# Packing the attention operands with six DMAs a pass instead of eighteen, from a queries' scratch that holds zeros between the heads

## The chip, the cores and the metric

The kernel runs on the 8 cores of one Trainium2 chip. Each core takes 4 of the 32 batches and holds all weights; the cores exchange nothing. The metric is device microseconds of the slowest core, as the median of several executions.

## What is computed

Two layers, each a gated cross attention followed by a gated feed-forward block, on x of 32 x 100 x 128 with a context of 32 x 1444 x 96:

```
x = x + tanh(g_xattn[0]) * attention0(layernorm(x), ctx)     # 16 heads of 8, 100 queries, 1444 keys
x = x + tanh(g_ffn[0])   * expert_attention(layernorm(x))    # 16 experts gate q, k, v and o
x = x + tanh(g_xattn[1]) * attention1(layernorm(x), ctx)
x = x + tanh(g_ffn[1])   * swiglu_experts(layernorm(x))      # 8 experts, two chosen, and a shared one
```

The change is in how the two attentions bring their queries and keys into the form in which TensorE multiplies them.

## The kernel before

**Passes and steps.** A pass is the attention of one layer for one batch, so a core runs 8 passes, j = 0 to 7. The program goes in steps, from -2 to 8. In step s the scores of pass s are computed (`main`), the maxima of pass s+1 are found (`coming`), and queries and keys of pass s+2 are projected and split (`prep`); the two feed-forward blocks lie between. A step has 48 units. Which small piece of work stands at which unit is a table (`OTHERS`, `_slot_users`), and every engine's program is written out in that order and synchronised by semaphores. The order on an engine is therefore fixed: an instruction that waits holds up all that stand behind it on its engine.

**What the packing does.** A score is a float32 product made of bfloat16 parts: a key is k0 + k1 + k2, a query q0 + q1 + q2, and six of the nine products are summed. One matmul does it for two heads at once: `Kp` has 96 partitions (6 terms x 2 heads x 8 dimensions) and 1444 keys for each of 8 pairs of heads; `Qp` has the same 96 partitions, and each partition is nonzero only in the 100 columns of its own head, zero in those of the other head of its pair. Three more partitions (96 to 98, `ROWS:ROWS + SH`) hold ones in `Kp` and the negated maximum of each query in `Qp`, so that the product comes out with the maximum subtracted.

The parts are made with (head in pair, dimension, pair) along the partitions, so they have to change partitions. They go through DRAM: `write_queries` writes the three parts of the queries, `qs`, to `qscr`, `write_keys` those of the keys, `ks`, to `kscr`, and `pack` reads them back into `Qp` and `Kp`. Each term of the sum is packed by DMAs of its own: for the queries 12 DMAs of 8 partitions (6 terms x 2 heads), for the keys 6 DMAs of 16 partitions. The zeros in `Qp` come from one memset at the start and are never overwritten.

**The maxima.** `shift_rows` waits for the maxima (semaphore `m_split`, set by VectorE at line 739), writes them to `mscr`, waits for that, and reads them into the three rows of `Qp`.

All these DMAs are issued by SyncE, in this order in step s (lines 490 to 497): `pack(s+1)`, `shift_rows(s+1)`, `write_queries(s+2)`, `write_keys(s+2)`. TensorE's first score of pass j waits for all DMAs of `pack(j)` (`pack_in`) and for `shift_rows(j)` (`shift_in`), lines 1030 to 1032.

**The start.** The program begins with a block of its own: SyncE issues the loads, GpSimd and VectorE set constants. All engines meet at its end (line 396) before the second block, with the steps, begins.

Of the kernel before, what the change touches and what calls it, by code (L numbers as in the profile page):

```python
# [22 lines left out]
NQ, D = 100, 128  # L23
NK, DC = 1444, 96
H = 16
HD = D // H
TOK = B * NQ
P = 128
# [9 lines left out]
PAIRS = H // 2  # L38
NK_ROW = NK + 4

TERMS = [0, 0, 0, 1, 1, 2]
QTERMS = [0, 1, 2, 0, 1, 0]
ROWS = len(TERMS) * 2 * HD
SH = 3
QUADS = H // 4
QW = 4 * NQ
# [11 lines left out]
MT = -(-MROWS // P)  # L58
MPAD = MT * P
MAXES = MT * NTH  # L60
EARLY = 12


# [151 lines left out]
def cols(n, width):  # L215
    return slice(n * width, (n + 1) * width)
# [86 lines left out]
def pipeline(nc, env, ap, moe_w):  # L303
# [13 lines left out]
    with st:  # L317
# [52 lines left out]
        space_free, raw_in, wdn_in = sem("space_free"), sem("raw_in"), env["wdn_in"]  # L370
        w_first, w_first_low = sem("w_first"), sem("w_first_low")

        PACKS = 16 * (2 * len(QTERMS) + len(TERMS))

        def slot_of(step, kind, i=0):
            return slots[slot_number(step, kind, i)]
# [13 lines left out]
                             "gates_ok", "init"))  # L390

        ones_bf, ones_ok, ones_in = kr.bitcast(BF16)[0:SH, 0:NK], sem("ones_ok"), sem("ones_in")
        ones, ssq, desc_i = xsT[:, 0:P], env["ssq"], env["desc_i"]
        sim_r, sim_t, sim_bits = sb("sim_r", [D, FE]), sb("sim_t", [D, FE]), sb("sim_bits", [D, FE], mybir.dt.int32)
        W_LOADS = 16 * 3
        with nc.Block() as block:  # L396
            @block.sync
            def _(sp):
                sp.dma_start(wkv_sb[:], ap["wkv"]).then_inc(w_in, 16)
                sp.dma_start(ctx_sb[:, 0, :], ap["ctxT"][0:DC, :]).then_inc(ctx_in[0], 16)  # L400
                sp.dma_start(x_sb[:].rearrange("q (b d) -> q b d", b=B), ap["x"].rearrange("b q d -> q b d")).then_inc(x_in, 16)
                sp.dma_start(columns[:], ap["columns"]).then_inc(w_in, 16)
                sp.dma_start(wqo_sb[:], ap["wqo"]).then_inc(w_in, 16)
                sp.dma_start(rows[:], ap["rows"].partition_broadcast(P)).then_inc(rows_in, 16)
                sp.wait_ge(ones_ok, 1)
                sp.dma_start(Kp[ROWS:ROWS + SH].rearrange("p b g n -> p (b g) n"),
                             ones_bf.unsqueeze(1).to_broadcast([SH, 2 * PAIRS, NK])).then_inc(ones_in, 16)
                sp.dma_start(ctx_sb[:, 1, :], ap["ctxT"][cols(1, DC), :]).then_inc(ctx_in[1], 16)
                sp.dma_start(env["f0_w"], ap["f0_w"]).then_inc(experts_in, 16)
                for b in range(2, B):  # L410
                    sp.dma_start(ctx_sb[:, b, :], ap["ctxT"][cols(b, DC), :]).then_inc(ctx_in[b], 16)

            @block.gpsimd
            def _(pool):
                nc.gpsimd.memset(ident[:], 0.0).then_inc(ident_ok, 1)
                nc.gpsimd.memset(causal[:], 0.0).then_inc(ident_ok, 1)
                nc.gpsimd.iota(desc_i[:], [[-1, FE]], base=FE, channel_multiplier=0).then_inc(desc_ok, 1)
                pool.wait_ge(ident_ok, 2)
                nc.gpsimd.affine_select(out=ident[:], in_=ident[:], compare_op=ALU.not_equal, fill=1.0, base=0,
                                        pattern=[[-1, P]], channel_multiplier=1).then_inc(const_ok, 1)  # L420

                nc.gpsimd.affine_select(out=causal[:], in_=causal[:], compare_op=ALU.is_ge, fill=-1e30, base=0,
                                        pattern=[[-1, NQ]], channel_multiplier=1).then_inc(const_ok, 1)
                nc.gpsimd.memset(V[:, :, :, :, HD:HD + 1].rearrange("p b t h o -> p (b t h o)"), 1.0).then_inc(const_ok, 1)

            @block.vector
            def _(dve):
                nc.vector.memset(ones_bf, 1.0).then_inc(ones_ok, 1)
                nc.vector.memset(ones, 1.0).then_inc(init, 1)
                nc.vector.memset(Qp[:], 0.0).then_inc(init, 1)  # L430
                nc.vector.memset(Qm[:, :, MROWS:MPAD], 0.0).then_inc(init, 1)
                dve.wait_ge(desc_ok, 1)
                nc.vector.tensor_copy(desc_f[:], desc_i[:]).then_inc(init, 1)
                nc.vector.tensor_copy(desc_r[:], desc_i[:, 0:E]).then_inc(init, 1)

        with nc.Block() as block:
            @block.sync
            def _(sp):
                def pack(j):

                    nb = j % 2
                    if j >= 2:
                        sp.wait_ge(scored, UNITS * (j - 1))
                    sp.wait_ge(q_out, 16 * (j + 1))
                    for t, part in enumerate(QTERMS):
                        for hh in range(2):
                            r = (2 * t + hh) * HD
                            dst = Qp[r:r + HD, nb, 0:MROWS].rearrange("d (g a c) -> d g a c", g=PAIRS, a=2)
                            src = qscr[nb, part, hh * 64:(hh + 1) * 64, :].rearrange("(d g) c -> d g c", g=PAIRS)
                            sp.dma_start(dst[:, :, hh, :], src).then_inc(pack_in[nb], 16)  # L450
                    sp.wait_ge(k_out, 16 * (j + 1))
                    for t, part in enumerate(TERMS):
                        r = 2 * t * HD
                        sp.dma_start(Kp[r:r + 2 * HD, nb, :, :],
                                     kscr[nb, part, :, 0:NK].rearrange("(r g) n -> r g n", g=PAIRS)).then_inc(pack_in[nb], 16)

                def write_keys(j):
                    if j >= 2:
                        sp.wait_ge(pack_in[j % 2], PACKS * (j // 2))
                    sp.wait_ge(k_split, NTH * (j + 1))  # L460
                    sp.dma_start(kscr[j % 2, :, :, 0:NK].rearrange("t p n -> p t n"), ks[:]).then_inc(k_out, 16)

                def write_queries(j):
                    if j >= 2:
                        sp.wait_ge(pack_in[j % 2], PACKS * (j // 2))
                    sp.wait_ge(q_split, j + 1)
                    sp.dma_start(qscr[j % 2].rearrange("t p c -> p t c"), qs[:]).then_inc(q_out, 16)

                def shift_rows(j):
                    nb = j % 2  # L470
                    if j >= 2:
                        sp.wait_ge(shift_in[nb], 16 * (j // 2))
                    sp.wait_ge(m_split, j + 1)
                    sp.dma_start(mscr[nb].rearrange("t (m p) -> m t p", p=P), mT[:]).then_inc(m_out, 16)
                    sp.wait_ge(m_out, 16 * (j + 1))
                    sp.dma_start(Qp[ROWS:ROWS + SH, nb, :], mscr[nb]).then_inc(shift_in[nb], 16)

                def prefetch(step):

                    sgu, sdn, wgu, wdn = moe_w  # L480
                    if step == 6:
                        sp.wait_ge(space_free, 1)
                        for dst, src in ((env["sgu_raw"], sgu), (env["sdn"], sdn),
                                         (env["wgu_raw"], wgu.rearrange("e d f -> d e f"))):
                            sp.dma_start(dst, src).then_inc(raw_in, 16)
                    if step == 7:
                        sp.wait_ge(k_out, 16 * PASSES)
                        sp.dma_start(env["wdn"], wdn.rearrange("e (a f) c -> f e a c", a=FC)).then_inc(wdn_in, 16)

                for step in STEPS:  # L490
                    if coming(step) is not None:
                        pack(coming(step))
                        shift_rows(coming(step))
                    if prep(step) is not None:
                        write_queries(prep(step))
                        write_keys(prep(step))
                    prefetch(step)
# [161 lines left out]
            def _(dve):  # L659
# [81 lines left out]
                def queries(step):  # L741

                    j = prep(step)
                    wait_full(dve, step, "Q")
                    if j >= 1:
                        dve.wait_ge(qm_ok, j)
                        dve.wait_ge(q_out, 16 * j)
                    now_read(nc.vector.tensor_scalar(q32[:], slot_of(step, "Q")[:, 0:NQ], bq_sb[:, j // B:j // B + 1],  # L748
                                                     HD ** -0.5, ALU.add, ALU.mult), step, "Q")

# [560 lines left out]
def build(nc, ap, out):  # L1311
    st = ExitStack()
    with st:
# [18 lines left out]
        for name, size in sizes.items():  # L1332
# [11 lines left out]
        env |= {"k32": key_space[:, 0:NK], "kr": key_space[:, NK:2 * NK],  # L1344
                "ks": key_space[:, 2 * NK:2 * NK + parts32].bitcast(BF16)[:, 0:3 * NK].rearrange("p (t n) -> p t n", t=3),
                "wdn": key_space[:, 0:E * FC * D].rearrange("p (e a d) -> p e a d", e=E, a=FC)}
        env["scr"] = (nc.dram_tensor("kscr", (2, 3, P, NK_ROW), BF16).ap(), nc.dram_tensor("qscr", (2, 3, P, NQ), BF16).ap(),
                      nc.dram_tensor("mscr", (2, SH, MPAD), BF16).ap())

        keys = env["k_r"][:].rearrange("p b n -> p (b n)")  # L1350
# [57 lines left out]
```

## Time and profile before

| | |
|---|---|
| median of 3 runs | 547.47 us (545.54 to 548.53) |
| the profiled execution's own time | 544.8 us |
| its span, from the first to the last instruction of the slowest core | 543.0 us |
| spans of the 8 cores | 532.8 to 543.0 us |
| TensorE busy | 442.6 us, 82% of the span |
| VectorE, ScalarE, GpSimd busy | 347.8, 302.8, 151.3 us |
| moved by DMA | 41.63 MB in 25129 packets |

The profile is of core 7, the slowest. An engine's busy time is the time in which it has an instruction in execution; SyncE (SP) does no arithmetic, its instructions are the issues of DMAs. The share of DMA is the mean busy share of 16 DMA engines.

### The profile page before, as it was taken

The page shows a single profiled execution, that of the slowest core. Times are in us where ns is not written, and L with a number is a line of the kernel's source. Part 1 is how long each engine was busy: PE and PEld are TensorE (multiplying, and loading weights), DVE is VectorE, ACT ScalarE, POOL GpSimd, SP SyncE. Part 2 cuts the span into 40 slices and gives each one's busy share as a digit, 9 for nine tenths or more (in the row PEclk, how much of TensorE's full clock was granted, in tenths as well). Part 3 has the DMA queues.
Part 4 walks back from the last instruction along what each step waited for, and adds up shares of the span by engine and source line. Part 5 has one row for each costly group of instructions (what it writes and reads, how often), then busy time and mean ns, then how long its engine had stood idle before and what let it go on. Part 6 is the DMA issues. An engine that isn't in the chain of part 4 may idle for free. (4 is left out here: it accounts for less than half of the span.)

```text
span 543.0 us, 13871 instructions; the slowest of 8 cores (532.8 to 543.0 us)
## 1 busy us (share of the span) xinstructions
PE 442.6 (82%) x5222; PEld 327.1 (60%) x5222; DVE 347.8 (64%) x980; ACT 302.8 (56%) x692; POOL 151.3 (28%) x127
## 2 busy tenths in 40 slices
PE   1594389798889887988799979979995788499996
PEld 0362257565667666856576757666673556368774
DVE  3898276568873878385946795567872322587663
ACT  0352285485764676455566665647883859255331
POOL 1727260225231604070504340342000022045410
PEclk9996597797989998998899999989997969699999
DMA  8839749139425902490039403850376780000000
GB/s 168 235 93 115 111 76 117 16 102 117 52 92 70 106 3 81 67 117 7 2 101 118 51 2 97 108 63 2 98 93 80 226 258 2 0 2 1 1 0 17
DMA packets 25129, 41.63 MB, mean 77 GB/s; under 512 B 11807, under 2 KB 12863, under 8 KB 24935
## 3 DMA queue, kind: packets, MB, share of 16 engines
q1 hardware_dynamic: 25063, 40.73, 43.8%
q8 instruction: 43, 0.70, 0.6%
q14 instruction: 23, 0.19, 0.2%
HBM read 30.82 MB, written 9.77 MB: 75 GB/s over the span
## 5 line engine op out<-in xcount | busy, mean ns | idle before, releaser
L631 ACT ACTIVATE probs<-scores 128x400 f32<-128x400 f32 (+1 forms) x384 | 177.8, 507 | 106.7 <-PE scores L1037 105.6
L957 PE MATMUL slot<-k_r,Qm 128*128 128x480 f32 (+1 forms) x312 | 142.6, 494 | 10.7 <-DVE k_r L701 4.7
L1037 PE MATMUL scores<-Qp,Kp 99*128 99x200 bf16 (+1 forms) x768 | 127.2, 266 | 13.8 <-DMA Qp<-mscr 8.6
L717 DVE TENSOR_REDUCE mx<-slot 128x1 f32<-128x484 f32 x104 | 68.4, 658 | 77.6 <-PE slot L957 77.2
L1051 PE MATMUL o_ps<-probs,V 128*9 128x100 f32 (+1 forms) x3072 | 93.1, 264 | 16.1 <-issue 16.1
L1037 PEld LDWEIGHTS scores<-Qp,Kp 99*128 99x128 bf16 (+1 forms) x768 | 62.4, 107 | 61.4 <-issue 32.3
L1051 PEld LDWEIGHTS o_ps<-probs,V 128*9 128x9 f32 (+1 forms) x3072 | 66.7, 95 | 36.4 <-issue 25.0
L957 PEld LDWEIGHTS slot<-k_r,Qm 128*128 128x128 f32 x312 | 62.6, 208 | 23.5 <-DVE mx L721 9.7
L611 ACT ACTIVATE over<-slot 128x480 f32<-128x480 f32 x104 | 60.1, 578 | 21.5 <-PE slot L957 21.4
L721 DVE CUSTOM_DVE_ANT_0 over<-slot,over 128x480 f32<-128x480 f32 x104 | 67.7, 651 | 5.6 <-PE slot L957 5.4
L506 POOL TENSOR_TENSOR key_space<-key_space 128x480 f32<-128x480 f32 (+1 forms) x24 | 26.6, 1109 | 127.0 <-DVE key_space L705 127.0
L519 POOL TENSOR_TENSOR Qm<-q,columns 128x1600 fp32r<-128x1600 f32 x8 | 23.0, 2872 | 120.6 <-DVE q L748 120.6
L946 PE MATMUL slot<-ctx,wkv 96*128 96x480 f32 (+1 forms) x48 | 25.8, 625 | 10.9 <-PEq L396 10.9
L951 PE MATMUL slot<-wkv,ctx 96*128 96x128 f32 (+1 forms) x192 | 32.2, 294 | 2.2 <-DVE mx L717 2.2
L951 PEld LDWEIGHTS slot<-wkv,ctx 96*128 96x128 f32 (+1 forms) x192 | 29.7, 202 | 5.0 <-DVE mx L717 3.1
L1201 ACT ACTIVATE silu<-clip 128x400 f32<-128x400 f32 x33 | 17.7, 536 | 24.9 <-DVE clip L1248 24.8
L573 ACT ACTIVATE V<-slot 128x256 f32<-128x256 f32 (+1 forms) x48 | 18.9, 394 | 20.6 <-PE slot L951 20.5
L511 POOL TENSOR_TENSOR key_space<-key_space 128x480 bf16<-128x480 f32 (+1 forms) x24 | 28.7, 1196 | 1.9
L508 POOL TENSOR_TENSOR key_space<-key_space 128x480 bf16<-128x480 f32 (+1 forms) x24 | 27.1, 1131 | 0.0
L1166 PE MATMUL y_ps<-hT,key_space 128*128 128x400 f32 x64 | 27.0, 508 | 0.0
L1261 DVE TENSOR_TENSOR hT<-silu,up_ps 128x400 f32<-128x400 f32 x29 | 16.5, 568 | 9.5 <-PE up_ps L1082 9.4
L566 ACT ACTIVATE key_space<-slot,columns 128x480 f32<-128x480 f32 (+1 forms) x24 | 15.8, 661 | 10.2 <-PE slot L946 10.0
(227 smaller groups left out, 609.9 us busy)
## 6 DMA issues: line engine op xcount, KB each, us to landing
Kp<-kscr SPq DMA_DIRECT2D x48, 361.0 KB
kscr<-key_space SPq DMA_DIRECT2D x8, 1083.0 KB, 5.6
expert_space<-in_f_wgu SPq DMA_DIRECT2D x1, 4096.0 KB, 17.4
ctx<-in_ctxT SPq DMA_DIRECT2D x4, 541.5 KB, 15.7
expert_space<-in_f_w SPq DMA_DIRECT2D x1, 2048.0 KB, 20.5
Qp<-qscr SPq DMA_DIRECT2D x96, 12.5 KB
qscr<-qs SPq DMA_DIRECT2D x8, 75.0 KB, 2.7
rows<-in_rows SPq DMA_DIRECT2D x1, 266.0 KB, 8.8
```

Of the source, the lines that this page charges most:

```text
L506: nc.gpsimd.tensor_tensor(kr[:, third], k32[:, third], ks[:, 0, third], ALU.subtract).then_inc(k_res, 1)
L508: nc.gpsimd.tensor_tensor(ks[:, 1, third], k32[:, third], ks[:, 0, third], ALU.subtract).then_inc(k_res, 1)
L511: nc.gpsimd.tensor_tensor(ks[:, 2, third], kr[:, third], ks[:, 1, third], ALU.subtract).then_inc(k_split, 1)
L611: done = nc.scalar.activation(over[:, (MT * j + tile) % 2, :], src[:, 0:NPAIR], ACT.Relu)
L631: nc.scalar.activation(probs[0:w, n % NP_], scores[0:w, n % NE, 0:QW], ACT.Exp).then_inc(exped, 1)
L717: now_read(nc.vector.tensor_reduce(mx[:, 0, i:i + 1], src[:, 0:CUT[1]], AX.X, ALU.max), step, kind, n)
L721: now_read(nc.vector.tensor_tensor_reduce(more, src[:, 0:NPAIR], more, 1.0, -3.0e38, ALU.add, ALU.max, mx[:, 1, i:i + 1]), step, kind, n)
L951: last = nc.tensor.matmul(slot[0:KW[t], c:c + D], ctx_sb[:, j % B, KS[t]:KS[t] + KW[t]], wv_sb[:, j // B, :], start=True, stop=True)
L957: last = nc.tensor.matmul(slot[:, 0:CUT[part + 1] - CUT[part]], rounded(Qm[:, j % 2, cols(i // NTH, P)]), rounded(k_r[:, j % 2, CUT[part]: ...
L1037: last = nc.tensor.matmul(scores[0:KW[n], unit % NE, cols(a, 2 * NQ)], Kp[0:ROWS + SH, nb, g, KS[n]:KS[n] + KW[n]], Qp[0:ROWS + SH, nb, co ...
L1051: last = nc.tensor.matmul(o_ps[32 * a:32 * a + HD + 1, cols(q, NQ)], V[0:KW[n], j % 2, n, 4 * q + a, :], probs[0:KW[n], unit % NP_, cols(a ...
L1166: nc.tensor.matmul(y_ps[:, 0:TOK], sdn if e == E else wdn[:, e, c, :], hT[:, k % NB, :], start=(k == 0), stop=(k == NC - 1)).then_inc(down ...
```

## The change

The terms are put in another order: part 0 of the queries stands in three of the six terms, part 1 in two, part 2 in one, and the terms are now sorted by the part of the queries. Rows 0 to 47 of `Qp` hold q0 three times, rows 48 to 79 q1 twice, rows 80 to 95 q2 once; beside them `Kp` holds k0, k1, k2, then k0, k1, then k0. So one DMA over 48, one over 32 and one over 16 partitions pack each operand. For the keys the source is a run of consecutive rows of `kscr`; for the queries it is 16 rows of `qscr` that are read three times, twice and once (`to_broadcast`).

`qscr` is now laid out as `Qp` is, with rows of 1600 elements for 8 pairs x 2 heads x 100 queries, in which the 100 columns of a row's own head are written and the others have to be zero. The zeros are copied once, by a new DMA of 96 rows from the cleared `Qp` at the end of the first block. `write_queries` needs two DMAs, one for each head of the pairs, and before the first one SyncE waits for the zeros. A read of the queries brings the zeros too: 96 rows of 3200 bytes instead of 768 pieces of 200 bytes.

```
-TERMS = [0, 0, 0, 1, 1, 2]
-QTERMS = [0, 1, 2, 0, 1, 0]
+PARTS = 3
+PARTS_AT = [(2 * HD * sum(PARTS - m for m in range(n)), PARTS - n) for n in range(PARTS)]
...
                 for b in range(2, B):
                     sp.dma_start(ctx_sb[:, b, :], ap["ctxT"][cols(b, DC), :]).then_inc(ctx_in[b], 16)
+                sp.wait_ge(init, 2)
+                sp.dma_start(qscr.rearrange("b t r c -> (b t r) c"), Qp[0:ROWS, 0, 0:MROWS]).then_inc(q_clear, 16)
...
-                    sp.wait_ge(q_out, 16 * (j + 1))
-                    for t, part in enumerate(QTERMS):
-                        for hh in range(2):
-                            r = (2 * t + hh) * HD
-                            dst = Qp[r:r + HD, nb, 0:MROWS].rearrange("d (g a c) -> d g a c", g=PAIRS, a=2)
-                            src = qscr[nb, part, hh * 64:(hh + 1) * 64, :].rearrange("(d g) c -> d g c", g=PAIRS)
-                            sp.dma_start(dst[:, :, hh, :], src).then_inc(pack_in[nb], 16)
+                    sp.wait_ge(q_out, 32 * (j + 1))
+                    for q_part, (r, count) in enumerate(PARTS_AT):
+                        dst = Qp[r:r + count * 2 * HD, nb, 0:MROWS]
+                        src = qscr[nb, q_part].unsqueeze(0).to_broadcast([count, 2 * HD, MROWS])
+                        sp.dma_start(dst, src).then_inc(pack_in[nb], 16)
                     sp.wait_ge(k_out, 16 * (j + 1))
-                    for t, part in enumerate(TERMS):
-                        r = 2 * t * HD
-                        sp.dma_start(Kp[r:r + 2 * HD, nb, :, :],
-                                     kscr[nb, part, :, 0:NK].rearrange("(r g) n -> r g n", g=PAIRS)).then_inc(pack_in[nb], 16)
+                    for r, count in PARTS_AT:
+                        src = kscr[nb, 0:count, :, 0:NK].rearrange("t (r g) n -> (t r) g n", g=PAIRS)
+                        sp.dma_start(Kp[r:r + count * 2 * HD, nb, :, :], src).then_inc(pack_in[nb], 16)
...
-                    sp.dma_start(qscr[j % 2].rearrange("t p c -> p t c"), qs[:]).then_inc(q_out, 16)
+                    if j == 0:
+                        sp.wait_ge(q_clear, 16)
+                    for hh in range(2):
+                        dst = qscr[j % 2, :, hh * HD:(hh + 1) * HD].rearrange("t d (g a c) -> a (d g) t c", g=PAIRS, a=2)
+                        sp.dma_start(dst[hh], qs[hh * (P // 2):(hh + 1) * (P // 2)]).then_inc(q_out, 16)
```

SyncE's rows from the end of the first block through the writes, the packing and the shift of pass 0, before the change; a name is destination<-source with the shape of the destination, and in brackets stand the semaphores that the row waits for:

```order
L411 DMA ctx<-in_ctxT 96x1444 x2
L396 UNCONDITIONAL_BRANCH
L437 UNCONDITIONAL_BRANCH [waits barrier_Pool_Activation_PE_DVE_SP_release]
L467 DMA qscr<-qs 128x3x100 [waits q_split]
L461 DMA kscr<-key_space 128x3x1444 [waits k_split]
L450 DMA Qp<-qscr 8x8x100 [waits q_out]
L450 DMA Qp<-qscr 8x8x100 x11
L454 DMA Kp<-kscr 16x8x1444 [waits k_out]
L454 DMA Kp<-kscr 16x8x1444 x5
L474 DMA mscr<-mT 13x3x128 [waits m_split]
```

The same stretch of SyncE after the change:

```order
L416 DMA qscr<-Qp 96x1600 [waits init]
L399 UNCONDITIONAL_BRANCH
L442 UNCONDITIONAL_BRANCH [waits barrier_Pool_Activation_PE_DVE_SP_release]
L473 DMA qscr<-qs 64x3x100 [waits q_clear,q_split]
L473 DMA qscr<-qs 64x3x100
L463 DMA kscr<-key_space 128x3x1444 [waits k_split]
L453 DMA Qp<-qscr 48x1x1600 [waits q_out]
L453 DMA Qp<-qscr 32x1x1600
L453 DMA Qp<-qscr 16x1600
L457 DMA Kp<-kscr 48x8x1444 [waits k_out]
L457 DMA Kp<-kscr 32x8x1444
L457 DMA Kp<-kscr 16x8x1444
```

One issue has come in behind the last context loads and ahead of the meeting of the engines, one more ahead of the keys' write; between the keys' write and the shift 18 issues have become 6. The order of the kinds is as before, and no other engine's rows are moved.

## Rows read from the trace of the kernel before

**Rows 1.** The page's second part: busy tenths in 40 slices of the span.

```profile
PE   1594389798889887988799979979995788499996
DMA  8839749139425902490039403850376780000000
```

**Rows 2.** Waits of TensorE: for what; us in total, times, longest.

```profile
PE scores L1037 <- DMA Qp<-mscr: 8.6, 1, 8.6
```

**Rows 3.** Timeline of TensorE around the first score: start, us, what, count [idle before <-releaser].

```profile
53.48 3.35 PE L957 MATMUL slot<-k_r,Qm 128*128 128x480 f32 x7 [0.45 <-DVE mx L717]
65.42 0.49 PE L1037 MATMUL scores<-Qp,Kp 99*128 99x200 bf16 x2 [8.59 <-DMA Qp<-mscr]
```

**Rows 4.** Timeline of SyncE: pass 0 from its keys' write on, and the shift of pass 1.

```profile
30.35 0.38 SPq L461 DMA_DIRECT2D kscr<-key_space  x1
30.78 9.13 SPq L450 DMA_DIRECT2D Qp<-qscr  x12
39.95 4.93 SPq L454 DMA_DIRECT2D Kp<-kscr  x6
52.88 0.35 SPq L474 DMA_DIRECT2D mscr<-mT  x1
62.51 0.25 SPq L476 DMA_DIRECT2D Qp<-mscr  x1
...
107.15 0.34 SPq L474 DMA_DIRECT2D mscr<-mT  x1
108.68 0.25 SPq L476 DMA_DIRECT2D Qp<-mscr  x1
```

**Rows 5.** Core 7 by stretches: busy us (x instructions) of each engine, PEclk, DMA share, GB/s.

```profile
20.00:22.00 2.00, 0.00 (x0) 0.00 (x0) 1.97 (x3) 0.00 (x0) 1.92 (x3) 1.00 1.03 218
...
26.00:28.00 2.00, 2.00 (x8) 1.49 (x8) 1.94 (x6) 1.31 (x4) 2.00 (x2) 1.00 0.07 25
...
31.00:35.00 4.00, 3.09 (x16) 2.08 (x16) 3.78 (x13) 1.60 (x4) 0.00 (x0) 1.00 0.94 275
...
42.50:60.50 18.00, 7.29 (x18) 4.30 (x18) 14.29 (x30) 2.91 (x6) 12.57 (x10) 0.56 1.05 119
```

**Rows 6.** Waits of SyncE, as in rows 2.

```profile
SPq L476 <- DMA mscr<-mT: 18.1, 8, 9.3
SPq L461 <- POOL key_space L511: 7.9, 1, 7.9
```

**Rows 7.** SyncE's issues in the first block, and VectorE's first instruction of the second.

```profile
3.62 0.95 SPq L406 DMA_DIRECT2D Kp<-key_space  x1
...
6.64 3.68 SPq L411 DMA_DIRECT2D ctx<-in_ctxT  x2
...
10.81 0.29 DVE L263 BATCH_NORM_STATS2 stat<-x_sb 100x6 f32<-100x128 f32 x1 [6.34 <-PEq L396]
```

**Rows 8.** Timeline of TensorE and SyncE on core 4, the second slowest (span 542.9 us).

```profile
53.67 3.35 PE L957 MATMUL slot<-k_r,Qm 128*128 128x480 f32 x7 [0.44 <-DVE mx L717]
63.46 0.49 PE L1037 MATMUL scores<-Qp,Kp 99*128 99x200 bf16 x2 [6.44 <-DMA Qp<-mscr]
...
53.07 0.35 SPq L474 DMA_DIRECT2D mscr<-mT  x1
61.78 0.25 SPq L476 DMA_DIRECT2D Qp<-mscr  x1
```

**Rows 9.** The keys' write to kscr, 8 of them: from issue to landing.

```profile
DMA to landing us min/median/max: 5.1/5.6/7.5
```

**Rows 10.** TensorE's clock around the first scores, as in rows 5.

```profile
65.40:68.90 3.50, 3.48 (x15) 2.32 (x16) 1.33 (x3) 2.50 (x6) 0.00 (x0) 0.53 1.00 213
```

**Rows 11.** SyncE in step 6, which packs the last pass.

```profile
395.81 4.81 SPq L454 DMA_DIRECT2D Kp<-kscr  x6
...
420.35 0.35 SPq L474 DMA_DIRECT2D mscr<-mT  x1
```

More of the change, by code:

```diff
@@ L39 @@
 NK_ROW = NK + 4
-TERMS = [0, 0, 0, 1, 1, 2]
-QTERMS = [0, 1, 2, 0, 1, 0]
-ROWS = len(TERMS) * 2 * HD
+PARTS = 3
+ROWS = PARTS * (PARTS + 1) // 2 * 2 * HD
 SH = 3
@@ L371, in pipeline @@
         w_first, w_first_low = sem("w_first"), sem("w_first_low")
-        PACKS = 16 * (2 * len(QTERMS) + len(TERMS))
+        PACKS = 16 * 2 * PARTS
         def slot_of(step, kind, i=0):
@@ L392, in pipeline @@
         ones_bf, ones_ok, ones_in = kr.bitcast(BF16)[0:SH, 0:NK], sem("ones_ok"), sem("ones_in")
+        q_clear = sem("q_clear")
         ones, ssq, desc_i = xsT[:, 0:P], env["ssq"], env["desc_i"]
@@ L746, in queries @@
                         dve.wait_ge(qm_ok, j)
-                        dve.wait_ge(q_out, 16 * j)
+                        dve.wait_ge(q_out, 32 * j)
                     now_read(nc.vector.tensor_scalar(q32[:], slot_of(step, "Q")[:, 0:NQ], bq_sb[:, j // B:j // B + 1],
@@ L1346, in build @@
                 "wdn": key_space[:, 0:E * FC * D].rearrange("p (e a d) -> p e a d", e=E, a=FC)}
-        env["scr"] = (nc.dram_tensor("kscr", (2, 3, P, NK_ROW), BF16).ap(), nc.dram_tensor("qscr", (2, 3, P, NQ), BF16).ap(),
+        env["scr"] = (nc.dram_tensor("kscr", (2, 3, P, NK_ROW), BF16).ap(), nc.dram_tensor("qscr", (2, PARTS, 2 * HD, MROWS), BF16).ap(),
                       nc.dram_tensor("mscr", (2, SH, MPAD), BF16).ap())
```

## The prediction

> **What bounds the kernel now.** I read the slices first. TensorE is busy in nearly all of the span; the two places where it is not, while DMA is busiest, lie in the first eighth: slices 4 and 5 (41 to 68 us) have digits 4 and 3 for PE and 9 and 7 for DMA [rows 1]. Later the digits of DMA go up and down between 0 and 9, and PE does not follow them. Then TensorE's waits: among them is a single one that a DMA ends, of 8.6 us [rows 2]. The timeline shows it: TensorE ends its maxima products at 53.48 + 3.35 = 56.83 and starts the first score at 65.42, when `Qp<-mscr` has landed [rows 3].
>
> SyncE's timeline says why the shift was late. It issued `mscr<-mT` at 52.88 and could issue `Qp<-mscr` only at 62.51 [rows 4]; of its eight waits there (18.1 us) this one took 9.3, so the other seven took 1.26 us each [rows 6]. The small write stood in the DMA engines' queues behind the keys' packing, which kept them full: DMA share 1.05 at only 119 GB/s from 42.5 to 60.5 us [rows 5]. So at the start the packing of pass 0 bounds the kernel, by what it delays. In later passes it does not: in step 6 the last packing DMA is issued by 400.6, and if the keys take 18 us as at the start, and begin 2.5 us after their first issue (42.5 - 39.95 there), they are in at 395.8 + 20.5 = 416.3, ahead of the shift of 420.35 [rows 4, 5, 11]. The other passes leave more room. Everything the change can give lies in the first 65 us.
>
> **Issue time on SyncE.** 12 issues of 9.13 us in all and 6 of 4.93 go [rows 4]. Three key issues at 4.93/6 = 0.82 are 2.5 us. A query DMA whose source repeats has its nearest row in `Kp<-key_space`, whose source also repeats, at 0.95; the present ones take 9.13/12 = 0.76 [rows 4, 7]. I take 3 x 0.85 = 2.6 us. But the 6.5 us that this frees on the queries are not all gained, since the keys' packing also waits for the keys' write. That was issued at 30.35; its landing takes 5.6 us as a median, 7.5 at most [rows 4, 9], so the first key DMA can go at 36.8 to 38.7 instead of 39.95 (as before the shift below).
>
> **What the zeros cost.** SyncE issues one more DMA before the engines meet, and the second block begins right behind SyncE's last issue (6.64 + 3.68 = 10.32; VectorE, idle for 6.34 us, starts at 10.81) [rows 7]. So this issue is on the path of all that follows. The two loads just ahead of it took 1.84 us each; the short issues of rows 4 take 0.25 to 0.38. I take 0.8, ends 0.4 and 1.9. The wait for `init` costs nothing: VectorE had finished the first block 6.34 us before the second began. The wait for the zeros ahead of the first query write is covered: behind that write SyncE sat 7.9 us, until 30.35, for the split keys [rows 4, 6]. The zeros are 307 kB behind loads that end near 26 us (DMA share 0.07 in the two us after it [rows 5]), about 1.5 us at 218 GB/s and 2 us of landing, so the two query writes go at some 29.5 us, in front of the keys' write at 31.2. Were the zeros later than that, each us would delay the keys' write and nothing else. In later passes a second query write of some 0.4 us stands ahead of the keys' write; nothing there waits closely for it.
>
> **The keys' transfer.** Bytes and pieces are the same: 6 x 361 KB, 2.22 MB in pieces of 2888 bytes, 48 for each of 16 engines if they share alike. What changes is that a DMA reaches 48 or 32 partitions instead of 16. The trace has three rows to hold against each other: 16 partitions, 119 GB/s with full queues; a context load into 96 partitions, 218; the keys' write out of 128 partitions, with the same 2888-byte pieces, 275 [rows 5]. So the engines and the piece size are not the limit, and the rate grows with the partitions in reach. Ends: 119 (18.6 us, no gain) and 275 (8.1 us). For 48 and 32 partitions I take the middle of the nearest two, 168 GB/s, 13.2 us. From the first issue at 36.8 + 0.8 = 37.6 and the 2.5 us to full load, the keys are in at 40.1 + 13.2 = 53.3.
>
> On the same rows the Trainium skill, "SBUF — State Buffer", section "Door 1: The DMA port swizzle", says that the rate depends on how many of 16 memory ports the partitions reach: 0 to 15 reach four (104 GB/s measured there), 0 to 63 eight (196). The trace's 119 GB/s for 16 partitions agrees with the first figure within a sixth. By the second the keys would take an estimated 11.3 us and be in at 51.4: the shift would be free on core 4 as well as on core 7 with 2 us to spare, and the first rival below would fall.
>
> **The queries' transfer.** 96 rows of 3200 bytes replace 768 pieces of 200: 307 kB instead of 154. At 275 GB/s that is 1.1 us spread over 16 engines, in the time in which SyncE waits for the keys' write: nothing. If few engines carry it, it is more; that is the second rival.
>
> **The sum.** Core 7: all up to the shift comes 0.8 later. `mscr<-mT` goes at 53.7, just when the keys are in. From its issue to that of `Qp<-mscr` an empty queue takes 1.53 us, as in pass 1 [rows 4], then 65.42 - 62.51 = 2.9 to the first score, which makes 58.1; TensorE's products end at 57.6. First score at 58.1 instead of 65.42: 7.3 us gained. Core 4 had less to lose: its products end at 57.02, its wait was 6.44 [rows 8]. With 0.8 they end at 57.8, and the shift lands at 53.07 + 0.8 + 1.53 + 1.68 = 57.1, so it gains 63.46 - 57.8 = 5.7. Its span of 542.9 becomes 537.2, core 7's 543.0 becomes 535.7: the slowest core gains 543.0 - 537.2 = 5.8.
>
> The clock adds a little. TensorE worked its first 3.5 us after the wait at 0.53 of full clock, nearly at the lower of its two levels, 1.2 and 2.4 GHz [rows 10]. Without the pause before them these products may come at the higher level sooner; at most 3.5 x 0.47 = 1.6 us, at least nothing. I take 0.5. So 5.8 + 0.5 = 6.3 us: the profiled execution's 544.8 becomes 538.5, and the median of the runs, 2.7 us above it, 547.5 - 6.3 = **541.2 us**.
>
> **Rivals.** *First: the keys' packing is no faster.* If what limits it is the reading of 2888-byte rows and not the partitions, 18.6 us remain, from 40.1 to 58.7, against 60.5 now. The shift then comes 1.8 us sooner on both cores, with the 0.8 already in it: 545.7. For it speaks that no row shows 48 partitions; against it that the keys' write moves the same pieces at more than twice the rate [rows 5].
>
> *Second, the slower side: the repeated queries sit on a few engines.* If a source read three times is dealt out by its repetition, the first DMA runs on 3 engines and the second on 2, and two engines carry 16 + 16 + 1 = 33 of the 96 rows, 106 kB. At the rate of the keys' write (275/16 = 17 GB/s an engine) that is 6.2 us from about 36.5, when the keys' write is through, until 42.7: these two start on the keys 2.6 us late, the keys are in at 55.9 and 2.2 of the gain go on core 7 and 1.4 on core 4. That is inside my range. At the rate of the present packing (119/16 = 7.4) it is 14.3 us, and with the keys as now, the two engines end at 36.5 + 14.3 + 18.6 = 69.4 instead of 60.5: 9 us slower, 556.5. It decides from the point at which the last engine ends past 60.5: a two-engine tail of over 7 us beyond the forecast's 53.3. One engine alone writing rows of its own partitions has little to be slowed by, which speaks against the higher price.
> The Trainium skill, "DMA: Bandwidth & Descriptors", section "Rules for kernel authors", states this dealing out: a leading dimension of c copies confines a DMA to at most c engines. No row of the trace before shows engines one by one.
>
> *Third: the time is given back.* The spans of the cores differ by 10 us with their mean clock, and a start without the pause could bring a low stretch elsewhere; half of the gain would leave 544.5.
>
> **How the numbers follow.** My forecast has 0.68, with its own range of 538 (full gain on the slowest core, 1.6 us of clock, 0.4 us for the zeros) to 544 (keys in at 56). The first rival has 0.14, the second at its higher price 0.07, the third 0.11. A measurement of this kernel can tell some 0.5%, 2.7 us, from no change. Faster, under 544.7: the forecast, and half of the third, with a little of the first: 0.76. Same: 0.17. Slower: the second, 0.07. The range for 8 in 10 reaches from 537.5 to the first rival and the rounding above it, 547.
>
> **What would show it.** The first score starts near 58 us and TensorE's wait for `Qp<-mscr` is gone or under 1 us; `mscr<-mT` to `Qp<-mscr` takes 1.5 us in pass 0 as in the others. The DMA rate during the keys' packing is 150 to 220 GB/s instead of 119. The second block begins 0.4 to 1.9 us later. From pass 1 on nothing moves but by a constant. I am wrong if the packing stays near 119 GB/s, if the DMA share falls to a few engines' worth with the packing still under way at 54 us, or if the first score comes early and the span does not follow.

## The result: 3.6% faster, three times the gain that was forecast

The changed kernel takes 526.5 us (524.6 to 527.3, 4 runs), the kernel before beside it 546.5: a ratio of 0.9642, 95% interval 0.9607 to 0.9677. The forecast was 541.2 with a range down to 537.5. So 20 us were gained where 6 were expected.

The profile after is of core 0 (span 522.7 us, the execution's own time 524.6); the others span 516.6 to 522.7. Its slices, TensorE and DMA:

```profile
PE   1594879898799979989798979998989787699996
DMA  8959674275049103930175006900771940000000
```

Against [rows 1], slices 4 and 5 of PE have risen from 4 and 3 to 4 and 8 (of the digits further on, slice 31, 407 to 421 us of the kernel before, rises from 5 to 9; the others differ by a tenth or two, both ways). TensorE's waits after, those that a DMA or no event ends (us in total, times, longest):

```profile
PE slot L963 <- issue: 1.9, 1, 1.9
PE scores L1043 <- DMA Qp<-mscr: 1.8, 1, 1.8
PE o_ps L1057 <- issue: 1.1, 1, 1.1
```

The 8.6 us of [rows 2] have become 1.8. But the view has two rows more, and the same list of the kernel before holds one, not shown ahead, that is larger than the wait on which the forecast rests:

```profile
PE o_ps L1051 <- issue: 16.1, 6, 6.2
```

"Issue" means that the profile knows of no event the engine waited for. 8.6 + 16.1 = 24.7 us before, 1.9 + 1.8 + 1.1 = 4.8 after: the difference of 19.9 is as large as the gain, and two thirds of it lie in a row that the prediction passed over. The two profiles are of different cores, so the mean of all eight is the fairer sum: these waits fall from 23.4 to 4.9 us (those that end with issue from 15.7 to 3.4), and the spans from 538.8 to 519.6, by 19.2.

**The start, as forecast.** SyncE after, the last issue of the first block and the packing of pass 0 (start, us, what, count):

```profile
7.80 2.60 SPq L416 DMA_DIRECT2D qscr<-Qp  x1
...
38.74 1.93 SPq L457 DMA_DIRECT2D Kp<-kscr  x3
53.30 0.32 SPq L480 DMA_DIRECT2D mscr<-mT  x1
57.35 0.24 SPq L482 DMA_DIRECT2D Qp<-mscr  x1
```

TensorE at the same place (in brackets the idle time ahead and what ended it), and two stretches of core 0 (busy time and count of PE, PEld, DVE, ACT, POOL, then PEclk, DMA share, GB/s):

```profile
53.90 3.35 PE L963 MATMUL slot<-k_r,Qm 128*128 128x480 f32 x7 [0.46 <-DVE mx L723]
59.06 0.49 PE L1043 MATMUL scores<-Qp,Kp 99*128 99x200 bf16 x2 [1.82 <-DMA Qp<-mscr]
```

```profile
42.00:54.00 12.00, 4.94 (x15) 2.75 (x15) 10.82 (x20) 2.71 (x6) 9.03 (x7) 0.66 1.03 158
59.00:62.50 3.50, 3.44 (x14) 2.27 (x15) 1.33 (x3) 2.46 (x5) 0.00 (x0) 0.50 0.83 199
```

The first score starts at 59.06 instead of 65.42 [rows 3]: 6.4 us. The keys move at 158 GB/s instead of 119 [rows 5].

**What the prediction did not look at.** TensorE of the kernel before, at the end of the keys' packing of pass 1 and of pass 7:

```profile
96.11 0.36 PE L1051 MATMUL o_ps<-probs,V 128*9 128x100 f32 x8
100.05 1.19 PE L1051 MATMUL o_ps<-probs,V 128*9 128x100 f32 x24 [3.57 <-issue]
```

```profile
416.87 0.52 PE L1051 MATMUL o_ps<-probs,V 128*9 128x100 f32 x8 [6.24 <-issue]
```

The products go in groups of 32, four units of eight, and each unit waits ahead of its first product alone, for its exponentials on ScalarE (`exped`, line 1049; the first of the four at times also for `V`). At 100.05 TensorE has done 8 and stopped for 3.57 us; at 416.87 it has done 24 and stopped for 6.24. ScalarE's last exponentials ahead of these stops ended at 96.84 and 410.59, so it is not they that are waited for. The other stops over 1 us on this core are 1.26 at 192, 2.68 at 247 and 2.01 at 361 us, and they lie inside a unit, behind 17, 5 and 1 of the 32 products, where the program waits for no semaphore at all:

```profile
358.91 0.25 PE L1051 MATMUL o_ps<-probs,V 128*9 128x100 f32 x1
361.17 0.87 PE L1051 MATMUL o_ps<-probs,V 128*9 128x100 f32 x31 [2.01 <-issue]
```

That is one stop for nearly every pass, about where its keys have come in (the keys of pass 1 were issued from 75.6 to 79.9 and take some 18 us).

TensorE's program comes by DMA. The page's third part has a queue of its own for instructions (packets, MB, share of 16 engines' span), here of the kernel before, whole span, and then the queues between 78 and 95 us:

```profile
q8 instruction: 43, 0.70, 0.6%
```

```profile
DMA packets 795, 2.05 MB, mean 121 GB/s; under 512 B 87, under 2 KB 87, under 8 KB 794
## 3 DMA queue, kind: packets, MB, share of 16 engines
q1 hardware_dynamic: 794, 2.04, 104.4%
q14 instruction: 1, 0.01, 0.4%
```

0.70 MB in 43 packets are 16 kB each. The span has 2 x 5222 instructions of TensorE, 243 for each packet, and no other engine has a tenth as many; so I take q8 for TensorE's. While the keys keep every DMA engine full, from 78 to 95 us, no packet of q8 comes through (one of q14, another instruction queue, does at 93.15); one of q8 starts at 75.41 and the next at 96.82. In between TensorE goes on with what it has:

```profile
75.50:96.50 21.00, 18.34 (x243) 13.54 (x232) 15.98 (x46) 13.79 (x34) 7.25 (x7) 0.84 0.95 107
```

These are 243 + 232 = 475 instructions, about two packets; then it stands still. The packet of 96.82 takes 1.77 us, and 1.46 us after its end, at 100.05, TensorE goes on. All 50 stops of this kind on the eight cores end so: 1.2 to 2.1 us after the end of a packet of q8. Of TensorE's 432 other waits over 0.25 us, 25 do. So the stops are waits for instructions. After the change, in the packing of the same pass, from 70 to 84 us, two come through:

```profile
q1 hardware_dynamic: 746, 2.02, 97.8%
q8 instruction: 2, 0.03, 1.5%
```

The theory: the keys' packing over 16 partitions holds up two things that stand behind it in the DMA engines' queues, the small shift write at the start, as forecast, and from pass 1 on TensorE's own instructions. The rivals: that the whole gain comes from the start; that it comes from the queries, or from there being fewer DMAs; or that the stops come from something other than full queues.

The Trainium skill, "Runtime: NRT & Kernel Launch", section "Instruction fetch mechanics", says that engines get their instructions in blocks of 16 KiB, 256 at a time, over a DMA queue of their own, that TensorE holds 2048 of them, and that the fetch is mostly hidden. The trace agrees with the size of the block. With the other two it does not: at none of the 50 stops had TensorE done more than 503 instructions since the start of the packet before, and they lasted up to 7.2 us.

### The profile page after: what moved, and what is told of

Read it like the earlier page. It is cut to its first block and busy times, and to the rows that moved or that the text cites. A ratio compares the mean times of both kernels' runs of the same rounds, so it can differ in the third digit from the quotient of the medians.

```text
span 522.7 us, 13785 instructions; the slowest of 8 cores (516.6 to 522.7 us)
## 1 busy us (share of the span) xinstructions
PE 440.1 (84%) x5222; PEld 326.1 (62%) x5222; DVE 348.6 (67%) x980; ACT 303.3 (58%) x692; POOL 151.5 (29%) x127
## 5 line engine op out<-in xcount | busy, mean ns | idle before, releaser
L963 PE MATMUL slot<-k_r,Qm 128*128 128x480 f32 (+1 forms) x312 | 142.4, 494 | 10.5 <-DVE k_r L707 4.7
L1043 PE MATMUL scores<-Qp,Kp 99*128 99x200 bf16 (+1 forms) x768 | 125.7, 263 | 8.3 <-ACT probs L637 6.1
L723 DVE TENSOR_REDUCE mx<-slot 128x1 f32<-128x484 f32 x104 | 68.4, 658 | 65.2 <-PE slot L963 64.8
L1043 PEld LDWEIGHTS scores<-Qp,Kp 99*128 99x128 bf16 (+1 forms) x768 | 61.3, 106 | 55.4 <-issue 24.8
L1057 PE MATMUL o_ps<-probs,V 128*9 128x100 f32 (+1 forms) x3072 | 90.2, 261 | 1.1 <-issue 1.1
L1057 PEld LDWEIGHTS o_ps<-probs,V 128*9 128x9 f32 (+1 forms) x3072 | 65.2, 94 | 20.5 <-issue 9.6
L957 PEld LDWEIGHTS slot<-wkv,ctx 96*128 96x128 f32 (+1 forms) x192 | 28.6, 196 | 6.5 <-DVE mx L723 4.6
L572 ACT ACTIVATE key_space<-slot,columns 128x480 f32<-128x480 f32 (+1 forms) x24 | 15.8, 662 | 10.9 <-PE slot L952 10.8
```

Source lines behind the costliest of these rows:

```text
L723: now_read(nc.vector.tensor_reduce(mx[:, 0, i:i + 1], src[:, 0:CUT[1]], AX.X, ALU.max), step, kind, n)
L957: last = nc.tensor.matmul(slot[0:KW[t], c:c + D], ctx_sb[:, j % B, KS[t]:KS[t] + KW[t]], wv_sb[:, j // B, :], start=True, stop=True)
L963: last = nc.tensor.matmul(slot[:, 0:CUT[part + 1] - CUT[part]], rounded(Qm[:, j % 2, cols(i // NTH, P)]), rounded(k_r[:, j % 2, CUT[part]: ...
L1043: last = nc.tensor.matmul(scores[0:KW[n], unit % NE, cols(a, 2 * NQ)], Kp[0:ROWS + SH, nb, g, KS[n]:KS[n] + KW[n]], Qp[0:ROWS + SH, nb, co ...
L1057: last = nc.tensor.matmul(o_ps[32 * a:32 * a + HD + 1, cols(q, NQ)], V[0:KW[n], j % 2, n, 4 * q + a, :], probs[0:KW[n], unit % NP_, cols(a ...
```

## The experiments

**Keys alone.** The kernel before, with its terms in the new order and the keys packed by the three DMAs; the queries keep their 12.

```
-TERMS = [0, 0, 0, 1, 1, 2]
-QTERMS = [0, 1, 2, 0, 1, 0]
+TERMS = [0, 1, 2, 0, 1, 0]
+QTERMS = [0, 0, 0, 1, 1, 2]
+PARTS_AT = [(0, 3), (48, 2), (80, 1)]
```

> The kernel before with the keys alone packed by three DMAs (48, 32, 16 partitions); the queries keep their twelve DMAs of 200-byte pieces, and no zeros are written. Theory (the keys' packing fills the DMA queues for 18 us a pass, and TensorE's own instructions, which come by DMA, stand behind it): the first score starts near 59 us, TensorE's unexplained idle time ahead of the products with the values (16.1 us in six pieces before) falls under 4 us, and the time is about 527, as with the whole change. Rival (the queries' 768 small pieces and the 9 us of SyncE's issues are what costs): the time stays within 3 us of 546.5.

Measured 526.6 us, ratio 0.960 (0.955 to 0.965): all of the gain. TensorE's waits:

```profile
PE scores L1037 <- DMA Qp<-mscr: 5.2, 1, 5.2
PE o_ps L1051 <- issue: 4.5, 3, 3.7
```

The 16.1 us have fallen to 4.5 (2.9 to 5.8 on the eight cores, where I had written under 4) with nothing done to the queries. The first score of this core, 5, starts at 62.44 and not near 59: behind the twelve query issues the first key DMA goes at 40.53.

**Queries alone.** The changed kernel, with its keys packed by six DMAs of 16 partitions again.

```
                     for r, count in PARTS_AT:
-                        src = kscr[nb, 0:count, :, 0:NK].rearrange("t (r g) n -> (t r) g n", g=PAIRS)
-                        sp.dma_start(Kp[r:r + count * 2 * HD, nb, :, :], src).then_inc(pack_in[nb], 16)
+                        for t in range(count):
+                            q = r + 2 * t * HD
+                            sp.dma_start(Kp[q:q + 2 * HD, nb, :, :],
+                                         kscr[nb, t, :, 0:NK].rearrange("(r g) n -> r g n", g=PAIRS)).then_inc(pack_in[nb], 16)
```

> The changed kernel with its keys packed by six DMAs of 16 partitions again; queries and zeros as changed. Theory: the keys' packing takes 18 us a pass again, the idle time ahead of the products with the values comes back to 12 to 18 us, the first score starts at 62 us or later, and the time is 541 to 549. Rival (queries): 527.

Measured 544.4, ratio 0.993 (0.987 to 0.999). The stops are there:

```profile
PE scores L1045 <- DMA Qp<-mscr: 6.9, 1, 6.9
PE o_ps L1059 <- issue: 6.4, 4, 4.2
PE slot L965 <- issue: 5.2, 1, 5.2
```

The stops are shorter than the 12 to 18 us that I expected, 10.8 us on the mean core against 15.7 before, but nearly all of the gain in time is the keys'.

**Rows apart.** The kernel before with all its 18 DMAs, of the same sizes, but the 16 rows of a term lie six partitions apart, from 0 to 95, instead of side by side; the queries' rows go with them.

```
-                            r = (2 * t + hh) * HD
-                            dst = Qp[r:r + HD, nb, 0:MROWS]...
+                            r = hh * HD * len(TERMS) + t
+                            dst = Qp[r:r + HD * len(TERMS):len(TERMS), nb, 0:MROWS]...
-                        r = 2 * t * HD
-                        sp.dma_start(Kp[r:r + 2 * HD, nb, :, :],
+                        sp.dma_start(Kp[t:ROWS:len(TERMS), nb, :, :],
```

> The kernel before with its 18 DMAs, each as large as before, but the rows of one term no longer next to each other: term t has partitions t, t + 6, t + 12 and so on to t + 90, so that each key DMA of 16 partitions reaches over 96. Theory with the cause in the partitions in reach: the keys' transfer takes under 14 us a pass, the idle time ahead of the products with the values falls under 5 us, time 525 to 532. Rival (it is the number of DMAs, or their size): the transfer stays at 18 us and the time within 3 us of 546.5.

Measured 520.2 us, ratio 0.949 (0.943 to 0.954), and once more beside other kernels:

> The kernel before with rows apart once more, beside the two above on one chip: 519 to 522 us, no wait of TensorE that ends with issue over 1.5 us.

521.2 us, 0.956 (0.951 to 0.961). Core 6 in the first of these, the stretch of the keys' packing, and SyncE's shift:

```profile
42.00:51.50 9.50, 2.90 (x11) 1.76 (x10) 8.73 (x16) 1.23 (x4) 6.95 (x5) 0.69 1.01 212
```

```profile
52.97 0.34 SPq L473 DMA_DIRECT2D mscr<-mT  x1
54.32 0.25 SPq L475 DMA_DIRECT2D Qp<-mscr  x1
```

16 partitions to a DMA as before, and 212 GB/s instead of 119. The shift finds empty queues (1.35 us from issue to issue), and on TensorE of this core neither a wait for `Qp<-mscr` nor one that ends with issue is left in the view. Number and size of the DMAs are as before, so fewer or larger ones are not needed for the gain; where their partitions lie brings it. This is the fastest kernel of the study, and its edit is three lines.

**First pass only.** The queries as changed; the keys by three DMAs in pass 0 alone and by six of 16 partitions from pass 1 on.

```
                     for r, count in PARTS_AT:
+                        if j == 0:
+                            ... the one DMA of the change
+                            continue
                         for t in range(count):
                             ... one DMA of 16 partitions
```

> Queries and zeros as changed; the keys by three DMAs in pass 0 alone, by six of 16 partitions in passes 1 to 7. Theory: only the gain at the start is left, the first score near 59 us instead of 65, and the idle time ahead of the products with the values stays at 12 to 18 us: 538 to 542, which is what was predicted for the whole change. Rival (an earlier start also mends what follows, by the clock or by the order in which engines meet): under 532.

Measured 540.5, ratio 0.986 (0.981 to 0.992), a gain of 7.5 us, close to the 541.2 and 6.3 of the prediction. The stops of the later passes are left:

```profile
PE o_ps L1065 <- issue: 7.3, 6, 2.0
PE slot L971 <- issue: 5.2, 1, 5.2
PE scores L1051 <- DMA Qp<-mscr: 3.7, 1, 3.7
```

So the forecast sum was that of the start, and the other 12 us (0.986 to 0.964) come from passes 1 to 7.

**One by one.** As queries alone, but from pass 1 on SyncE waits for each key DMA before it issues the next, so that never more than one key DMA stands in the queues. It takes away the suspected cause and leaves the 16 partitions.

```
                             sp.dma_start(Kp[q:q + 2 * HD, nb, :, :], ...).then_inc(pack_in[nb], 16)
+                            sent += 16
+                            if j >= 1:
+                                sp.wait_ge(pack_in[nb], sent)
```

> As the kernel with the queries alone changed (keys by six DMAs of 16 partitions, 544.4 us), but from pass 1 on SyncE waits for each key DMA to land before it issues the next, so that the transfer is no faster, indeed longer, but never more than one key DMA stands in the queues. Theory (a block of TensorE's instructions waits for what stands in the queues ahead of it): the idle time ahead of the products with the values falls from some 15 us to under 4 us, and the time is 528 to 535. Rival (the slow transfer itself does it, however it is queued): 544 or more.

Measured 545.2, ratio 0.998 (0.9955 to 0.9999): the time was missed. Core 1, TensorE's waits and SyncE's issues for pass 1:

```profile
PE scores L1049 <- issue: 14.4, 2, 11.5
```

```profile
74.10 30.92 SPq L459 DMA_DIRECT2D Kp<-kscr  x6
```

The row of `o_ps` is gone, on all eight cores. But six transfers in turn take 30.9 us and are not done when the first scores of passes 1 and 7 are due, and those scores now wait, 2.9 and 11.5 us; SyncE, which waits for the last key DMA, issues the shift only behind it (109.82 and 420.07). On the mean core these waits are 11.1 us, the stops of queries alone were 10.8: the time that the rival named comes from another wait. A single stop in the middle passes can't be priced from this kernel, so the edit was put where there was room:

**One by one in passes 2 to 6.** The same with `if 2 <= j <= 6`.

> As the kernel in which every key DMA is waited for before the next is issued, but only for passes 2 to 6, where no first score came late; passes 1 and 7 send their six key DMAs of 16 partitions together as in the kernel before. The output is the reference's. Theory: the waits of TensorE that end with issue between 150 and 380 us (together 4 to 8 us a core with the six sent together) are gone, those of passes 1 and 7 remain, and no score waits for keys; 537 to 541 us. Rival, that sending one by one costs by itself what it saves: 544 to 547 us.

Measured 536.4 (536.1 to 536.6), ratio 0.983 (0.979 to 0.987). Between 100 and 385 us TensorE has no wait that ends with issue, on any core; queries alone had 2.9 to 8.7 us of them there, a core. In step 6, where pass 7 is packed with six DMAs at once, all eight stop as before, for 3.2 to 6.1 us; core 4, the slowest, in the list of waits:

```profile
PE slot L969 <- issue: 5.7, 1, 5.7
```

Slower transfers, which no computing engine waits for, made the kernel some 5.6 us faster than queries alone (0.993 to 0.983; the intervals just don't overlap), and the stops are 5.6 us on the mean core instead of 10.8. That is what the theory asks for, and none of the rivals gives it: no byte, no DMA and nothing at the start was changed.

**Extra copies.** Rows apart, and from pass 1 on six more DMAs behind the keys, of the same bytes and pieces, from `kscr` to another place in DRAM. It fills the queues again without touching a partition.

```
+                    if j >= 1:
+                        for t, part in enumerate(TERMS):
+                            sp.dma_start(kextra[nb, t], kscr[nb, part, :, 0:NK]).then_inc(pack_in[nb], 16)
```

> The kernel before with rows apart (520.15 us, no row of TensorE that ends with issue) and, from pass 1 on, behind the six key DMAs six more of the same bytes in the same 2888-byte pieces, which copy the parts from kscr to another place in DRAM and touch no partition; pass 0 is as it was. The output is the reference's. Theory, that a block of instructions stands behind whatever fills the queues: the queues are full for some 18 us a pass again instead of 9 to 10, and waits of TensorE that end with issue come back, above all 4 to 7 us in step 6; 526 to 536 us. Rival, that the stops come from the few partitions themselves, whose ports the blocks or TensorE's operands need: no such waits, 520 to 523 us.

Measured a ratio of 0.971 (0.964 to 0.978) beside 0.956 (0.951 to 0.961) for rows apart in the same round: slower by some 8 us. The profiled execution is the fastest of this kernel, 5.4 us behind that of rows apart (525.8 against 520.4), and its stops are 4.3 us on the mean core against 0.3. Core 4, the slowest (span 523.9 us): TensorE's wait, and DMA in slices of 1 us from 60 to 100 us:

```profile
PE o_ps L1055 <- issue: 4.1, 4, 2.7
```

```profile
DMA  9733211388899999999999999999994100000189
```

The queues are full for some 22 us of the packing of pass 1 again (before, for 18 to 19), and stops come back in step 6 on all eight cores, where rows apart have at most 1.2 us. So full queues bring the stops also when what fills them touches no partition. But the stops are 1.7 to 3.5 us and not the 4 to 7 that I wrote down; before, they were 6.2 to 7.2 on every core. In step 6 the packet that ends the stop starts 7.9 to 13.1 us behind the one before it here, against 17.0 to 18.4 before, so the instructions are held back less. The keys stand first in the queues here and move fast, so a packet of 16 kB that meets them is through sooner; that is argued, not shown.

**Both, and the zeros later.** Three kernels asked if more is to be had: the changed one with its 48 and 32 rows spread over all 96 (48 even ones, then 32 and 16 odd ones); the changed one with the zeros' DMA behind the meeting of the engines; and both edits at once.

```
-PARTS_AT = [(2 * HD * sum(PARTS - m for m in range(n)), PARTS - n) for n in range(PARTS)]
+PARTS_AT = [(slice(0, 96, 2), 3), (slice(1, 64, 2), 2), (slice(65, 96, 2), 1)]
```

> The changed kernel with its three row groups laid apart: 48 rows on the even partitions 0 to 94, 32 on the odd ones 1 to 63, 16 on the odd ones 65 to 95. Theory (partitions in reach): the keys' transfer goes from 14 us to 9 to 11 us, what is left of the waits at the first score and of the idle time goes, 518 to 522 us against 526.5. Rival (the transfer has fallen low enough to hide everywhere): 525 to 528.

> The changed kernel with the DMA of the zeros issued at the start of the second block, where SyncE waits for the queries anyway. If the issue ahead of the meeting of all engines costs what was taken for it (0.8 us, ends 0.4 and 1.9), the second block begins earlier by that and the time falls by as much: 524.6 to 526. Rival (the meeting waits for something else): no change, 526.5.

> Rows laid apart and zeros issued late, both together, the candidate for the fastest version: 517 to 521. It is to be held against the kernel before with its rows laid apart (520.15 us), which has no zeros, the short query pieces and 18 DMAs: if packing the queries by three DMAs is worth anything once the keys are fast, this one is faster by over 1 us; else it is not.

Measured 522.4 (ratio 0.956, 0.952 to 0.961), 528.9 (0.966, 0.962 to 0.971) and 523.1 (0.9575, 0.954 to 0.961). Spreading the rows brings the changed kernel to where the kernel before gets by the same means, so with quick keys the packing of the queries by three DMAs is worth nothing that can be measured. Moving the zeros gained nothing either.

## Why the prediction was wrong, by its own steps

**"Everything the change can give lies in the first 65 us": this step failed.** So did what it rests on, "In later passes it does not [bound]": passes 1 to 7 gave 12 of the 20 us (0.986 to 0.964). The check behind it was right for what it checked: keys of pass 7 in at 416.3, ahead of the shift at 420.35. But it asked only who waits for the keys, and not who waits behind them. At the start I had seen that a small write behind the packing is held up, and did not ask what else uses the same engines in the other passes. The answer stood in the list of waits that I had read, 16.1 us, nearly twice the row I built on; "among them is a single one that a DMA ends" is true of the labels and false of the waits, since packets of q8 ended those of "issue". "Later the digits of DMA go up and down, and PE does not follow them" misled as well: stops of 1 to 4 us don't show in slices of 13.6, and the one of 6.24, up to 416.87, stood there as the 5 of slice 31, with DMA at 6, and was passed over.

**The start: right in the main.** First score forecast at 58.1, seen at 59.06; gain 6.3 forecast, 7.5 measured with the keys changed in pass 0 alone (4.5 to 10.5 by its interval). By its terms it is 53.30 + 4.05 + 1.71 where the sum had 53.7 + 1.53 + 2.9: that the shift's landing and the zeros took less made up for over half of the longer middle term, which is luck.

**The keys' transfer: right, a little short.** 168 GB/s forecast, 158 measured. The keys' write landed after 7.3 us and not the median 5.6, and the first key DMA went at 38.74 instead of 37.6. So the queues were not quite empty when the shift came: 4.05 us from `mscr<-mT` to `Qp<-mscr`, against 1.53 forecast, and 1.82 of TensorE's wait are left, where under 1 us was named.

The Trainium skill, "SBUF — State Buffer", section "Door 1: The DMA port swizzle", was cited ahead with 196 GB/s for eight ports; the three DMAs got 158. By its map of the partitions, rows six apart from 0 to 95 reach 13 or 14 of the 16 ports instead of four; the 212 GB/s of rows apart against 119 agree with the direction of that.

**The issue times.** 1.93/3 = 0.64 us a key DMA and, of 1.90 for three, 0.63 a query DMA; forecast 0.82 and 0.85. The zeros' issue took 2.60 us, beyond its ends of 0.4 and 1.9. Yet the second block begins at 11.00 instead of 10.88 on TensorE, since the two context loads ahead of it took 1.83 instead of 3.68 [rows 7]: it cost 0.1 us, and to move it gained nothing.

**The clock.** 0.5 us were put down for it; TensorE's first 3.5 us behind the wait ran at 0.50 of full clock, against 0.53 [rows 10]. Nothing there. What the prediction left out is the clock behind the stops. Core 7 of the kernel before, ahead of the stop of 3.57 us and behind it:

```profile
92.00:96.40 4.40, 4.40 (x65) 3.22 (x64) 2.84 (x8) 3.92 (x12) 0.19 (x1) 1.00 1.03 113
100.00:104.00 4.00, 3.95 (x57) 2.92 (x60) 1.05 (x4) 1.80 (x4) 0.00 (x0) 0.50 0.01 4
```

TensorE works at the lower of its two levels for these 4 us. Behind the stops of 2.68, 2.01 and 6.24 us the first 3.4 to 3.8 us have 0.56, 0.64 and 0.52, behind that of 1.26 us 1.00. So a stop can cost more than its length: the 24 products behind it took 1.19 us, where 32 took 0.88 at 407.37. Over all cores the mean clock rose from 0.926 to 0.937 with the change, and TensorE's busy time fell from 440.6 to 436.7 us; how much of that is the stops' is not shown.

**The rivals.** None came true. Of the second, few engines for repeated rows, there are signs: DMA after, 62 to 78 us in slices of 0.4:

```profile
DMA  8999899421111111146699999999999999999999
GB/s 144 202 159 238 152 260 316 117 64 72 64 64 64 48 48 48 48 107 191 260 296 180 123 123 123 144 137 173 130 144 108 123 130 123 130 144 116 130 149 209
```

From 65.2 to 68.8 us, behind the query DMAs of 61.2 and ahead of the keys, one or two tenths of the engines, two or three, move 48 to 72 GB/s. That is what its mechanism would give, at its low price and in time in which nobody waits; that these are the queries' repeated rows is read from their place alone. "From pass 1 on nothing moves but by a constant" fell with the first step. Half of the gain, in the third rival, leaves 547.5 - 3.15 = 544.35 and not 544.5.

## What stays open

How long a stop is for a given packing isn't settled: extra copies filled the queues as long and gave half of the stop. With the queries alone the stops fell from 15.7 to 10.8 us on the mean core, and why is not shown. And the lead of rows apart over the spread change (520 to 521 against 523) is inside the intervals.

## What to carry to other kernels

An engine whose stall stands in the list of waits as "issue", in the middle of a run of like instructions, and at the end of a stretch in which DMA is full, may be out of instructions: lay the instruction queue's packets beside that stretch, and see whether the engine goes on just behind one. The label alone does not tell it; in one by one it stood on scores that waited for keys. When a long transfer is costed, ask not only who needs its data in time, but what stands behind it, the engines' own programs included. And before DMAs are merged to make them faster, spread the rows of each over the partitions: it costs no instruction, and here gave more than merging.

## What the runs showed of the hardware that was not expected

- DMAs of 16 partitions went from 119 to 212 GB/s when the same rows lay six partitions apart.
- TensorE's instructions share the DMA engines with the data: none of 43 blocks came in 17 us of full queues, and TensorE stood still five to eight times in a run, for up to 7.2 us, 13.5 to 17.2 us in all on a core. Each of the 50 stops ended 1.2 to 2.1 us behind a block.
- TensorE's clock was 0.50 for 4 us behind a stop of 3.57 us, and 1.00 ahead of it.
- Slowing a hidden transfer down (some 30 us instead of 18 a pass, in five passes) made the kernel 1% faster than with the same DMAs all at once, because the blocks got through.
